# Layer 0 of two fused attention blocks: one undivided P-times-V burst for groups 0 to 10, and fills cut small and spread over the blocks

**Trace summary.** How to read it: one execution, slowest core, us unless ns; L and a number is a source line. 1 busy time by engine, 2 the same in 40 slices (tenths; PEclk the granted TensorE clock), 3 DMA queues, 4 the chain that set the end, 5 groups by cost and what they waited for, 6 DMA issues and landing times.

```text
span 3460.6 us, 43285 instructions
## 1 busy us (share of the span) xinstructions
PE 3388.7 (98%) x17224; PEld 2533.8 (73%) x17224; DVE 2000.1 (58%) x2855; ACT 1503.6 (43%) x2363; POOL 615.5 (18%) x411
## 2 busy tenths in 40 slices
PE   8999999999999999999999999999999999999989
PEld 6666886668866688666886678766787667876668
DVE  5577346773567625675356753668436683366643
ACT  1555226542265423654236531466325562255511
POOL 0124002240022400233003320033200241012300
PEclk8999999999999999999999999999999999999999
DMA  9123023230232302223032230322203122132110
GB/s 340 39 85 98 26 69 87 71 110 13 82 86 62 107 16 101 68 68 110 7 113 56 68 107 13 122 50 62 104 16 122 49 62 101 43 98 59 31 46 31
DMA packets 93654, 259.10 MB, mean 75 GB/s; under 512 B 28432, under 2 KB 38928, under 8 KB 83216
## 3 DMA queue, kind: packets, MB, share of 16 engines
q1 hardware_dynamic: 93456, 256.34, 23.8%
HBM read 191.00 MB, written 29.66 MB: 64 GB/s over the span
## 4 chain that ended last, share of the span: by engine, by line
PE 82%; DVE 9%; issue 5%; ACT 4%; DMA 0%; POOL 0%; SPq 0%; POOLq 0%; DVEq 0%; ACTq 0%
PE ops L518 19%; PE sps L562 13%; PE ops L621 12%; PE tps L608 10%; PE sps L598 10%; PE sps L518 8%; PE tps L518 4%; DVE nmax L1101 4%; PE sps L532 2%; PE sps L661 2%; ACT pr L832 2%; DVE osum L1131 1%; PE sps L505 1%; DVE p_odd L1107 1%; DVE kb L1078 1%
## 5 line engine op out<-in xcount | busy, mean ns | idle before, releaser
L832 ACT ACTIVATE pr<-sps,nmax 128x1024 f32<-128x1024 f32 x576 | 642.7, 1116 | 677.9 <-DVE nmax L1101 375.2
L1101 DVE TENSOR_REDUCE nmax<-sps 128x1 f32<-128x1024 f32 x512 | 623.2, 1218 | 126.7 <-PE sps L598 121.2
L608 PE MATMUL tps<-idn,pr 128*128 128x128 f32 x4608 | 610.3, 273 | 31.6 <-DVE p_odd L1107 19.9
L608 PEld LDWEIGHTS tps<-idn,pr 128*128 128x128 f32 x4608 | 533.6, 140 | 130.2 <-DVE p_odd L1107 29.1
L1363 POOL TENSOR_TENSOR kq<-osum,rb 64x512 fp32r<-64x512 f32 x64 | 98.4, 1537 | 1967.9 <-DVE osum L1131 1967.4
L518 PE MATMUL sps<-kq,xn 128*128 128x512 f32 x1536 | 362.8, 393 | 0.0
L518 PEld LDWEIGHTS sps<-kq,xn 128*128 128x128 f32 x1536 | 284.8, 188 | 57.3
L518 PE MATMUL ops<-xn,wqk 128*128 128x512 f32 x1152 | 292.2, 400 | 10.5 <-DVE kb L1078 10.5
L598 PE MATMUL sps<-kb,qb 128*128 128x512 f32 x1024 | 293.1, 408 | 0.0
L598 PE MATMUL sps<-kq 128*128 128x512 f32 x1024 | 284.5, 401 | 3.8 <-ACT pr L832 1.7
L518 PE MATMUL ops<-pt,v 128*128 128x256 f32 (+1 forms) x1536 | 271.4, 337 | 0.0
(11 more groups left out here) (133 smaller groups left out, 4073.1 us busy)
## 6 DMA issues: line engine op xcount, KB each, us to landing
rb<-inverse_sums SPq DMA_DIRECT2D x144, 256.0 KB, 3.7
pt<-m_split SPq DMA_DIRECT2D x16, 2048.0 KB, 10.2
wqk<-wqk_split SPq DMA_DIRECT2D x31, 1024.0 KB, 4.8
kq<-kq SPq DMA_DIRECT2D x64, 256.0 KB, 4.2
y<-in_x SPq DMA_DIRECT2D x8, 2048.0 KB, 8.2
kb<-kb SPq DMA_DIRECT2D x64, 256.0 KB, 4.2
out_x<-y SPq DMA_DIRECT2D x64, 256.0 KB, 2.0
wp<-wp_split SPq DMA_DIRECT2D x30, 512.0 KB, 4.7
```

The costliest lines, as they stand in the source:

```text
L608: last = nc.tensor.transpose(tps[h][:, j * P:(j + 1) * P], pr[:, i % 2, (4 * h + j) * P:(4 * h + j + 1) * P], idn[:])
L832: nc.scalar.activation(pr[:, i % 2, :], sps[unit[0]][:], ACT.Exp, bias=nmax[:, i % 4:i % 4 + 1], accum_out=rsum[:, i // GRP % 2, i % GRP:i ...
L1101: op.tensor_reduce(out=nmax[:, i % 4:i % 4 + 1], in_=src[:], axis=AX.X, op=ALU.max, negate=True).then_inc(maxed, 1)
```

**Timings so far.**

| | before |
|---|---|
| median of 3 runs | 3464.3 us (3462.0 to 3466.97) |
| the profiled execution's own time | 3462.5 us |
| span of its trace | 3460.6 us |
| TensorE matmul busy | 3388.7 us (98%), 17224 instructions |
| VectorE busy | 2000.1 us (58%) |
| ScalarE busy | 1503.6 us (43%) |
| GpSimd busy | 615.5 us (18%) |
| mean granted TensorE clock | 0.995 |
| chain that ended last | PE 82%, DVE 9%, issue 5%, ACT 4% |

**Reference program.**

```python
def _L0_conv_ref(x, gamma, beta, w_qkv, b_qkv, w_proj, b_proj):      # 8 heads of 64 channels
    x_norm = group_norm(x, gamma, beta)                              # 32 groups, eps 1e-5
    qkv = jnp.einsum('bchw,oc->bohw', x_norm, w_qkv) + b_qkv[None, :, None, None]
    q, k, v = jnp.split(qkv, 3, axis=1)                              # each reshaped to (B, 8, 64, 1024)
    attn = jnp.einsum('bhcn,bhcm->bhnm', q, k) * hd ** (-0.5)
    attn = jax.nn.softmax(attn, axis=-1)
    out = jnp.einsum('bhnm,bhcm->bhcn', attn, v)
    out = out.reshape(B, C, H, W)
    proj = jnp.einsum('bchw,oc->bohw', out, w_proj) + b_proj[None, :, None, None]
    return x + proj

def _L1_conv_ref(x, ...):                                            # one head of 512 channels
    hn = group_norm(x, gamma, beta)                                  # eps 1e-6
    q, k, v = (conv1x1(hn, w, bias).reshape(b, c, h * w) for w, bias in (q, k, v))
    attn = jax.nn.softmax(jnp.einsum('bci,bcj->bij', q, k) * 512 ** -0.5, axis=-1)
    out = conv1x1(jnp.einsum('bcj,bij->bci', v, attn).reshape(b, c, h, w), proj_w, proj_b)
    return x + out
```

**Modification.** P times V of groups 0 to 10 is one burst of 16 matmuls in the second unit of the group after (groups 11 to 14 keep two halves, group 15 comes at the end in both kernels), and its move and join come in the unit behind it. A K or Q half of the next pair is cut into three parts of four matmuls in three consecutive units; the units that hold a burst get no fill. The projection's tiles stand two to a group, in its third and fourth unit, mostly in the bank of P times V; pair 2's second column half, formerly behind the last group, becomes fills in the last pair. The next batch's input for the normalisation statistics comes in four chunks into a row buffer that layer 0 doesn't otherwise use, its statistics are taken over 16 units starting at unit 17, and the whole input is loaded later, for the normalised values from unit 49. Semaphore counts, bank counts and the order of DMA issues follow. The number of matmuls is the same.

```diff
-U_STAT = 2 * BLK + 10
-U_MEAN = 3 * BLK + 1
-U_VAR = U_MEAN + 2
-U_COEF = U_VAR + 2
+U_STAT = BLK + 1
+U_MEAN = 2 * BLK + 2
+U_VAR = U_MEAN + GRP
+U_COEF = U_VAR + 3
+U_VALUE = 3 * BLK + 1
+G_NORM = U_VAR // GRP - 1
 assert S_BATCH % 2 == 0 and PRO % 2 == 0
-def fill_of(u):
-    p, i = divmod(u, BLK)
-    if u < GRP:
-        return "k", u // 2, 0, range(KT // 2 * (u % 2), KT // 2 * (u % 2 + 1))
-    if p < PAIRS - 1 and i < 8 and i % 2 == 0:
-        return ("k", "q")[i // 4], i // 2 % 2, 0, range(KT)
-    if 0 < p < PAIRS - 1 and i >= 8:
-        return "o", (i - 8) // KT, (i - 8) % KT, range(KT)
-    if u in (U_MEAN, U_VAR):
-        return "g", 0, u == U_VAR, range(KT)
+Fill = namedtuple("Fill", "kind p h c lo hi bank")
+def whole_burst(g):
+    return GRP * (g + 1) < (PAIRS - 1) * BLK
+def pv_of(u):
+    g, i = u // GRP - 1, u % GRP
+    if g < 0 or i != 1 and (i != 3 or whole_burst(g)):
+        return None
+    return g, range(MT) if whole_burst(g) else range(MT // 2 * (i // 2), MT // 2 * (i // 2 + 1))
+def joined_at(u):
+    g = u // GRP - 1
+    if g >= 0 and whole_burst(g) and u % GRP == 2:
+        return g
+    if g >= 1 and not whole_burst(g - 1) and u % GRP == 0:
+        return g - 1
     return None
-def fill_ends(u):
-    return fill_of(u) is not None and fill_of(u)[3][-1] == KT - 1
-def fill_index(u):
-    return sum(fill_ends(n) for n in range(u))
-FILLS = fill_index(UNITS)
-BANK_POST = (GROUPS0, FILLS)
-BANK_BATCH = (GROUPS0 + 6, FILLS + 6)
-def last_k(p):
-    return max(u for u in range(p * BLK, p * BLK + BLK) if fill_ends(u) and fill_of(u)[0] == "k")
+def spread_fills():
+    at = [[] for _ in range(UNITS)]
+    for p in range(1, PAIRS):
+        u = (p - 1) * BLK
+        first = ((u - 2, 0, 4), (u - 1, 4, 8), (u, 8, 12)) if p > 1 else ((0, 0, 6), (1, 6, 12))
+        for n, (kind, h) in enumerate((("k", 0), ("k", 1), ("q", 0), ("q", 1))):
+            parts = first if n == 0 else [(u + GRP * n - 2 + i, 4 * i, 4 * i + 4) for i in range(3)]
+            for unit, lo, hi in parts:
+                at[unit].append(Fill(kind, p, h, 0, lo, hi, 0 if (p, n) == (1, 0) else 1))
+    for p in range(PAIRS - 1):
+        u = (p + 1) * BLK
+        places = (((6, 0), (7, 0), (10, 0), (11, 0), (14, 0), (15, 0), (18, 0), (19, 0)),
+                  ((6, 0), (7, 0), (10, 0), (11, 0), (14, 0), (15, 0), (18, 1), (20, 1)),
+                  ((8, 1), (10, 1), (12, 1), (14, 1)))[p]
+        for n, (i, bank) in enumerate(places):
+            n += NH * KT - len(places)
+            at[u + i].append(Fill("o", p, n // KT, n % KT, 0, 3, bank))
+    at[U_MEAN].append(Fill("g", 0, 0, 0, 0, 1, 0))
+    at[U_VAR].append(Fill("g", 0, 0, 1, 0, 1, 0))
+    return at
+FILLS = spread_fills()
+def ends(f):
+    return f.hi == {"k": 12, "q": 12, "o": 3, "g": 1}[f.kind]
+def fills(b, u):
+    return [f for f in FILLS[u] if f.kind != "g" or b < B - 1]
+def bank_uses(b):
+    count, use = [0, 0], {}
+    for u in range(UNITS):
+        if pv_of(u) is not None and pv_of(u)[1][0] == 0:
+            use["pv", pv_of(u)[0]] = 0, count[0]
+            count[0] += 1
+        for f in fills(b, u):
+            if f.lo == 0:
+                use[f.kind, f.p, f.h, f.c] = f.bank, count[f.bank]
+                count[f.bank] += 1
+    use["pv", GROUPS0 - 1] = 0, count[0]
+    return use, (count[0] + 1, count[1])
+USES = [bank_uses(b) for b in range(B)]
+FIRST_TILE = next(f for at in FILLS for f in at if f.kind == "o")
+POSTS = 6
+BANK_BATCH = [n + POSTS for n in USES[0][1]]
...
-                for p in range(PAIRS):
-                    if p < PAIRS - 1:
-                        k, n = fill_bank(b, last_k(p))
-                        sp.wait_ge(o_free[k], n + 1)
-                        double_k(p + 1)
-                    spread_inverse(b * R_BATCH + 4 * p, 0)
-                    if p < PAIRS - 1:
-                        k, n = fill_bank(b, p * BLK + 6)
+                r = b * R_BATCH
+                for p in range(PAIRS - 1):
+                    spread_inverse(r + 4 * p, 0)
+                    if p == 1 and not last_batch:
+                        x_chunk(b, 1)
+                    if p == 2:
+                        k, n = tile_bank(b, 0, NH - 1, KT - 1)
                         sp.wait_ge(o_ready[k], n + 1)
-                        if p < PAIRS - 2:
-                            sp.dma_start(wqkf, WQK_D[p + 2]).then_inc(wqk_in, 16)
-                        elif not last_batch:
-                            sp.dma_start(xa[:], x[b + 1]).then_inc(x_in, 16)
-                    for g in range(1, 4 if p < PAIRS - 1 else 3):
-                        spread_inverse(b * R_BATCH + 4 * p + g, g % 2)
-                    if 0 < p < PAIRS - 1:
-                        k, n = fill_bank(b, p * BLK + BLK - 1)
-                        sp.wait_ge(o_ready[k], n + 1)
-                        sp.dma_start(wpf[(p + 1) % 2], WP_D[p + 1]).then_inc(wp_in, 16)
+                        sp.dma_start(wpf[0], WP_D[2]).then_inc(wp_in[0], 16)
+                    k, n = half_bank(b, "k", p + 1, 1)
+                    sp.wait_ge(o_free[k], n + 1)
+                    double_k(p + 1)
+                    spread_inverse(r + 4 * p + 1, 1)
+                    if p == 1 and not last_batch:
+                        x_chunk(b, 2)
+                    spread_inverse(r + 4 * p + 2, 0)
+                    if p == 1 and not last_batch:
+                        x_chunk(b, 3)
+                    k, n = half_bank(b, "q", p + 1, 1)
+                    sp.wait_ge(o_ready[k], n + 1)
+                    if p < PAIRS - 2:
+                        sp.dma_start(wqkf, WQK_D[p + 2]).then_inc(wqk_in, 16)
+                    elif not last_batch:
+                        sp.dma_start(xa[:], x[b + 1]).then_inc(x_in, 16)
+                    spread_inverse(r + 4 * p + 3, 1)
+                    if p == 0 and not last_batch:
+                        x_chunk(b, 0)
+                spread_inverse(r + GROUPS0 - 4, 0)
+                k, n = tile_bank(b, 1, NH - 1, KT - 1)
+                sp.wait_ge(o_ready[k], n + 1)
+                sp.dma_start(wpf[1], WP_D[3]).then_inc(wp_in[1], 16)
+                spread_inverse(r + GROUPS0 - 3, 1)
+                spread_inverse(r + GROUPS0 - 2, 0)
...
-            def pv0(b, g, part):
+            def pv0(b, g, blocks):
                 p, head, h = group_of(g)
                 k, n = pv_bank(b, g)
-                if part == 0:
+                if blocks[0] == 0:
                     pe.wait_ge(o_free[k], n)
-                pe.wait_ge(t_free[part], b * T_BATCH + GRP * g + GRP + 1)
                 ch = (2 * p + head) * HD
-                for m in range(4 * part, 4 * part + 4):
-                    last = mm(ops[k][own[m % 2], :], v32[:, m, ch:ch + HD], pts[g % 2][:, m, :],
-                              start=m < 2, stop=m >= MT - 2)
-                if part == 1:
+                for half in range(2):
+                    if MT // 2 * half in blocks:
+                        pe.wait_ge(t_free[half], b * T_BATCH + GRP * g + GRP + 1)
+                        for m in range(MT // 2 * half, MT // 2 * (half + 1)):
+                            last = mm(ops[k][own[m % 2], :], v32[:, m, ch:ch + HD], pts[g % 2][:, m, :],
+                                      start=m < 2, stop=m >= MT - 2)
+                if blocks[-1] == MT - 1:
                     last.then_inc(o_ready[k], 1)
-            def fill(b, u):
-                kind, h, c, ks = fill_of(u)
-                if kind == "g":
-                    gn_matmul(b, GN_NEXT, int(c))
+            def fill(b, f):
+                if f.kind == "g":
+                    gn_matmul(b, GN_NEXT, f.c)
                     return
-                p = u // BLK
-                k, n = fill_bank(b, u)
-                if ks[0] == 0:
+                k, n = fill_bank(b, f)
+                if f.lo == 0:
                     pe.wait_ge(o_free[k], n)
-                cols = slice(h * HALF, (h + 1) * HALF)
-                if kind == "o":
-                    if c == 0:
-                        pe.wait_ge(o_split, b * GROUPS0 + 4 * (p - 1) + h + 4)
-                        pe.wait_ge(wp_in, b * (16 * PAIRS) + 32)
-                    last = split_mm(ops[k][:], [[wp[:, (p - 1) % 2, l, c * P:(c + 1) * P] for l in range(2)]],
-                                    [[o_of[(p - 1) % 2][l][:, cols] for l in range(2)]])
+                cols = slice(f.h * HALF, (f.h + 1) * HALF)
+                if f.kind == "o":
+                    if f.c == 0:
+                        pe.wait_ge(o_split, b * GROUPS0 + 4 * f.p + f.h + 4)
+                        pe.wait_ge(wp_in[f.p % 2], b * 32 + 16 * (f.p // 2) + 16)
+                    last = split_mm(ops[k][:], [[wp[:, f.p % 2, l, f.c * P:(f.c + 1) * P] for l in range(2)]],
+                                    [[o_of[f.p % 2][l][:, cols] for l in range(2)]])
                 else:
-                    pe.wait_ge(wqk_in, b * (16 * PAIRS) + p * 16 + 48)
```

(149 more changed lines are left out.)

7 lines of the change are left out of this document (2 added, 5 removed).

**Predicted.** TensorE, busy for 98% of the span, was taken to bound the kernel where the change acts. The terms gave 3464 - 29 - 10 - 8 + 10 = 3427 us; the stated forecast was 3429 us, between 3416 and 3446.

**Effect.** The kernel now needs 1.2% less time.

| | before | after |
|---|---|---|
| median | 3463.15 us (3460.89 to 3466.97) | 3420.06 us (3418.54 to 3422.69) |
| span of the trace | 3460.6 us | 3418.4 us |
| TensorE matmul busy | 3388.7 us | 3359.1 us |
| VectorE busy | 2000.1 us | 2033.8 us |

The ratio is 0.9875, with a 95% interval of 0.9858 to 0.9892: 43 us faster. The number of matmuls is the same, 17224.

A forecast was written before the change was run, and what follows sets the result against it.

The forecast's parts named there:

- the undivided burst: P times V: one burst of sixteen instead of two of eight saves 0.33 us, 88 times, 29 us.
- K and Q banks that hadn't been read: 12-matmul fills: sixteen waits for a bank still unread by VectorE, 10.5 us in all, should vanish; put down as 10 us.
- fewer waits for VectorE's copies: Transposes: about half of 19.9 us of waiting for VectorE's copy should go; put down as 8 us.
- 10 us given back: Last head pair's early VectorE input pass and last batch's final normalisation: time lost again, put down as +10 us.
- The pass over the next batch's input: VectorE, early in the last head pair, beside blocks with little TensorE work: gives some back, within the +10 us.
- The up to 3 us for the last batch's final normalisation: Last batch: no next-batch work hides it, and a projection moved ahead leaves up to 3 us more open.
- How small the fills are should cost nothing: the same multiplications are issued: K and Q fills: cutting them into small parts was claimed to cost 0 us.
- The strongest rival: Short non-burst blocks: 0.5 us transpose stalls, one or two per group, 3480 or 3525 us; chance of slower 0.03.

**Why the prediction was right, and where a step of it was wrong.**

The forecast was 3429 us, within 3416 to 3446, faster by more than 0.2% with 0.93; measured were 3420.06 us. Point by point:

- **The main cause is the undivided burst, with the fills placed so that its price isn't paid elsewhere.** The forecast was 0.33 us saved for each of 88 bursts, 29 us. With the bursts of the changed kernel cut in two again, inside the same unit, the time rose from 3420.06 to 3444.41 us: 24 us, 0.28 us each. The traces of the two, taken from the first transposes of layer 0 to the end (3309.5 and 3338.1 us), so without a start that differed by 7 us between these executions, give 28.6 us, 0.32 us each. So mechanism and size came as forecast, as far as these runs can tell. What is saved is not a matmul but the entry into a burst and the end of one: in the trace 4.85 us of transposes and two bursts became 4.55 us. The Trainium skill, "TensorEngine Tiling (Array Packing)", section Key Properties, says that changing the tiling mode drains TensorE; the bursts write 64 of 128 columns (128*64 in the rows) and everything around them 128, so by that rule each burst would pay for a change of mode on both sides. The trace agrees as far as it goes: entering a burst after the transposes takes 0.96 us where a fill takes 0.79. No run here changed the tile's shape, so the cause of the 0.3 us inside the engine was not shown, only that it goes with the number of bursts.
- **The rest is waits.** The forecast put down 10 us for K and Q banks that hadn't been read, 8 us of fewer waits for VectorE's copies, and 10 us given back. The first went wholly (10.5 us in 16 places, none after). The copies gave 15 us (19.9 and 1.7 us became 1.8 and 4.7), twice what was forecast. Given back were 11.4 us in the two normalisation matmuls, in a place that the forecast hadn't seen; that the sum came near the forecast's 10 us is luck. The pass over the next batch's input, for which it was put down, costs less than it did: 0.47, 0.19 and 0.33 us a batch in the last pair after, 1.10, 0.24 and 0.34 us before. The up to 3 us for the last batch's final normalisation didn't come: its wait for the first statistics is 5.9 us after against 4.3 before, but 4.3 us too in a run with the same order there. With ScalarE's part the listed waits in layer 0 fell from 34.8 to 20.8 us, 14 us. Which part of the change took away which wait was not separated: no run took back the move of the projection tiles, the earlier joins or the spread statistics alone.
- **A wait costs more than its listed idle time.** Before, the two halves of a set of transposes started 0.81 us apart (617.07 and 617.88 us) with 0.21 us listed between them; without a wait four transposes take 0.44 us (eight last 1.04 us in the rows, four 0.60). So a listed 0.21 us cost 0.37. In the kernel before with the burst alone they were 1.84 us apart with 1.23 us listed, again 0.17 us more. A fill that waited for its bank cost 0.25 us beyond its listed 0.64 (109.15 to 110.83 us, where 0.79 is usual). Layer 0 had 70 listed waits before, 16 of them of fills, and 45 after; that makes some 5 us, an estimate from these rows. With it the traces add up: 29 us for the bursts, 14 and 5 for the waits are 48 us, and from the first transposes of layer 0 to the end the trace after is 48 us shorter. The medians, 43 us apart, hold the uneven start too.
- **"How small the fills are should cost nothing: the same multiplications are issued" is the step that was wrong.** For TensorE's own work it holds: three units with four matmuls of a fill each take 8.13 us, one with twelve and two without a fill 8.15 us. What it left out is the waits: small fills don't cost, but large ones do, and up to far more than the whole gain. With each K or Q half in one fill of 12 matmuls in the group's last unit the changed kernel took 3542.24 us, 122 us more, with 104 us of waits before the transposes. With the same whole fills in the group's first unit, so that their evacuation falls beside the burst, it took 3446.63 us, 27 us more. So with whole fills 96 us hang on where the fill ends, and at the place that the change has for its end 27 us on its size; small fills that end a unit earlier weren't run. TensorE issues the same instructions in all three; what differs is how long VectorE has, unit by unit, for two evacuations (1.53 us), a row maximum (1.23) and a copy (0.68), before the transposes need the bank that the copy frees.
- **The strongest rival was real and was avoided by the change's other half.** It said that short units behind the burst make the transposes stall 0.5 us at a time. In the changed kernel no such stall shows behind a burst of a group from 0 to 10. But the burst alone, put into the kernel before, with the fills as they were, made it 78 us slower: 3541.54 us, with 101 us of waits for the copies where 22 were. There a unit of 1.8 us has no burst and no fill any more and stands right behind a fill of 12. The forecast priced the burst and the waits as independent terms, and they are not: the undivided burst takes 2 us of cover from one unit of four. What keeps this from being paid is, by the runs with whole fills, above all that a K or Q half now ends right ahead of the burst, and less that it comes in parts of four.

**What to carry to other kernels.**

On an engine that is busy for 98% of the span, fewer switches between kinds of work can be a gain (here some 0.3 us for each burst less), but only if every step keeps enough of its work to cover what the other engines do in that step: when one piece is made larger, cut the filler so that the steps that lose it get some. Let a fill end just before the longest step, since its evacuation comes in the step behind; here the place of the end was worth 96 us with whole fills, and the small size 27 at the better place. A listed wait isn't a gain waiting to be taken: moving the small matmuls whose waits came to 11.4 us put 15.5 us before the next burst. And before two kernels are compared by a few us, look where their traces begin to differ: here the start of the program, the same work in both, took 6 to 7 us more in some executions than in others.

**What the runs showed of the hardware that I had not expected.**

A wait of TensorE inside the transposes costs 0.16 to 0.17 us beyond the idle time that the profile lists, at 0.21 us listed as at 1.23 us, by starts of the instructions around it. The Trainium skill, "Perfetto Trace Analysis", section Tensor Engine Instruction (MATMUL, LD_WEIGHTS), says that TensorE's end times in a profile are a model and not a measurement. The trace agrees: the transposes after a wait last 0.66 us in the rows and the next work starts 0.41 to 0.58 us after them, so only the distance from start to start is to be read as a cost. Short stalls appear in no list of waits at all, such as 0.94 us from a start of transposes to the next fill where 0.79 is usual.

The start of the program took one of two times, whatever the order of the work behind it: in seven traces layer 0's first transposes start at 101.8 to 102.8 us with a mean granted clock of 0.72 or 0.73 between 30 and 60 us, or at 108.6 to 108.9 us with 0.63 or 0.64.

The busy time of TensorE can't be compared between orders of the same work either: it is 3386.3 us in the kernel that is 78 us slower, 3388.7 us before and 3359.1 us after, with 17224 matmuls in each.
